# A graph network on one core: extra matmuls behind the edge sums, and fewer waits on scatters and gathers

## The chip, the cores and the metric

The kernel runs on one core of a Trainium2 chip. The metric is the device time of one execution in microseconds (us). The core has five engines that run beside one another: TensorE (PE; its weight loads are listed as PEld), VectorE (DVE), ScalarE (ACT), GpSimd (POOL) and SyncE (SP). They wait for one another on semaphores that the program names.

## The reference, cut to what matters

The input is a graph of 3125 nodes with 256 features and 50000 edges, `src` and sorted `dst`. Eight blocks follow one another: graph layer and mixer, feed-forward layer, and so on. Six times the kernel must compute a sum over edges, once in a GCN and five times in GAT layers:

```python
out = jax.ops.segment_sum(alpha[:, :, None] * h[src], dst, num_segments=n)
```

Here `h` is a table of node rows (256 wide, in one GAT layer 512), and `alpha` is the softmax of an attention score per edge and head. The GCN has no `alpha` but factors per node.

## The kernel before

**Sorting the edges.** `sort_edges` computes for each edge its place in a list padded so that each tile of 128 edges belongs to one block of 125 destination nodes. There are 391 groups of 128 edges (FE) and 416 tiles (ET). GpSimd writes one group at a time with an indirect DMA, a scatter, `Scatter.send` (L1759). 265 groups are scattered inside `sort_edges` (L1871 to L1877): a scatter waits until the one two before it has landed, on two semaphores used in turn. The other 126 go out beside the first feed-forward layer (FFN) of `mix0`, in `Scatter.gpsimd` (L1762), with a memset of a scratch tile between two of them. SyncE then waits for all and loads the sorted list (`Scatter.sync`). A stage (`Stage`) ends with a barrier of all engines.

**Attention weights.** `edge_weights` (L2184) computes `alpha` with row loads on SyncE's queue, one-hot matmuls on TensorE (L2276) and products on VectorE (L2348). In three of the GAT layers GpSimd already gathers the first 24, 48 or 40 tiles of the sums that follow (`sums.slots`), each waiting for the one two before it (L2229 to L2234).

**Edge sums.** `EdgeSums` and `aggregate` work tile by tile, 416 tiles. GpSimd gathers 128 rows of the table into a slot of `R` (L2456). ScalarE and VectorE scale them by `alpha` (L2468, L2490), VectorE copies the weights in behind them ("tails", L2485). VectorE also makes one-hot matrices for a batch of TB = 4 tiles at a time (L2474). TensorE multiplies one-hot by rows into one of 5 PSUM banks (L2525; for the 512-wide layer two matmuls, 3 double banks, L2523), and VectorE adds the bank to the accumulator (L2508, L2506). The ring of waits is: a gather waits until TensorE has finished the tile that used its slot (`summed`), an add waits for its tile (`summed`), and a tile waits for the add that frees its bank (`put`). An f32 matmul is two records in the profile.

TensorE's waits before a tile are few: for a batch of 4 it waits once for the last of its preparations, and at each even tile for ScalarE's scaling of that tile and the next (L2513 to L2520).

In the GCN a ranking of the nodes runs on VectorE beside the sums. In the last GAT layer the sums run beside a state scan (`state_scan`, L3036 to L3160): there TensorE has the scan's own matmuls behind each batch of tiles, 2 banks, and 20 slots.

Of the kernel before, what the change touches and what calls it, by code (L numbers as in the profile page):

```python
# [17 lines left out]
P = 125  # L18
# [1730 lines left out]
class Scatter(Idle):  # L1749


    def __init__(self, G, s, later):
        self.G, self.now = G, FE - later
        self.rows, self.place = s.sb("edge_rows", [128, F, 4], I32), s.sb("edge_place", [128, F], I32)
        self.scattered, self.fetched = [s.sem(f"scattered{j}") for j in range(2)], s.sem("fetched")
        self.rest, self.rested = s.sb("rest", [128, 256]), s.sem("rested")

    def send(self, pool, f):
        pool.indirect_dma_start(self.G.sorted[:, :], bass.IndirectOffsetOnAxis(ap=self.place[:, f:f + 1], axis=0),  # L1759
                                self.rows[:, f, :], None).then_inc(self.scattered[f % 2], 16)  # L1760

    def gpsimd(self, pool):  # L1762
        for f in range(self.now, FE):
            self.send(pool, f)
            pool.memset(self.rest[:, :], 0.0).then_inc(self.rested, 1)
            pool.wait_ge(self.rested, f - self.now + 1)

    def sync(self, sp):
        for j in range(2):
            sp.wait_ge(self.scattered[j], 16 * len(range(j, FE, 2)))  # L1770
        sp.dma_start(self.G.edges[:, :, :], self.G.sorted[0:ET * 128, :].rearrange("(p j) w -> p j w", p=128)).then_inc(self.fetched, 16)
        sp.wait_ge(self.fetched, 16)


def sort_edges(nc, G, I, scatter):
# [5 lines left out]
    with Stage(nc) as s:  # L1781
# [32 lines left out]
        with nc.Block() as block:  # L1814
# [41 lines left out]
            @block.gpsimd  # L1856
            def _(pool):
                pool.memset(raw[:, :, :, :], N).then_inc(made, 1)
                scores.gpsimd(pool)
                pool.memset(nothing[:, :], 0.0).then_inc(nothing_made, 1)  # L1860
                pool.memset(fill[:, :, :], 0).then_inc(made, 1)
                pool.wait_ge(made, 2)
                pool.memset(fill[:, :, 1:3].bitcast(F32), -1.0).then_inc(made, 1)
                pool.iota(batch_i[:, :], pattern=[[1, NG]], base=0, channel_multiplier=0).then_inc(made, 1)
                pool.iota(spare_i[:, :], pattern=[[P, T]], base=ET * 128, channel_multiplier=1).then_inc(made, 1)
                pool.memset(late[:, :], 0.0).then_inc(made, 1)
                pool.wait_ge(made, 6)

                pool.affine_select(out=late[:, :], in_=late[:, :], compare_op=ALU.is_ge, fill=float(ET * 128), base=E % 128 - 1,
                                   pattern=[[-128, 2]], channel_multiplier=-1).then_inc(made, 1)  # L1870
                pool.wait_ge(filled, 16)  # L1871
                for f in range(scatter.now):
                    if f % FB == 0:
                        pool.wait_ge(placed, f // FB + 1)
                    if f >= 2:
                        pool.wait_ge(scatter.scattered[f % 2], 16 * (f // 2))
                    scatter.send(pool, f)  # L1877

            @block.tensor
# [304 lines left out]
def edge_weights(nc, G, AL, H, TW, loops, everywhere, sums, spare=None):  # L2184
# [6 lines left out]
    with Stage(nc) as s:  # L2191
# [25 lines left out]
        with nc.Block() as block:  # L2217
            @block.gpsimd
            def _(pool):
                for t in range(T):  # L2220
                    pool.indirect_dma_start(fill[:, :], bass.IndirectOffsetOnAxis(ap=G.first_at[:, t:t + 1], axis=0),
                                            AL[:, t, H:2 * H], None).then_inc(dmoved, 16)
                pool.wait_ge(dmoved, 16 * T)
                for g in range(CT):
                    pool.indirect_dma_start(d0[:, g, :], None, fill[:, :],
                                            bass.IndirectOffsetOnAxis(ap=G.tile_first[:, g:g + 1], axis=0)).then_inc(dgot, 16)
                for g in range(CT):
                    at = g * TT * 128
                    pool.dma_start(dT[:, g, :, :], fill[at:at + TT * 128, :].rearrange("(t q) h -> t q h", t=TT)).then_inc(dload, 16)  # L2229
                if sums:  # L2230
                    for g in range(sums.slots):
                        if g >= 2:
                            sums.landed(pool, g - 2)
                        sums.gather(pool, g)  # L2234

            @block.sync
# [194 lines left out]
class EdgeSums:  # L2431


    def __init__(self, G, s, table, W, H, TW, acc, slots, room=None, bank=0, banks=None, split=None):
        self.G, self.table, self.W, self.H, self.TW, self.acc, self.slots = G, table, W, H, TW, acc, slots
        self.HT = TW.shape[2] if H else 0
        self.WH = W + self.HT
        self.wide = self.WH > 512
        self.bank = bank
        self.banks = banks or (3 if self.wide else 5)  # L2440
        self.C = W // H if H else W
        self.split = split or (0 if H <= 1 else H // 2)
        if room is None:
            self.R = s.sb("R", [128, slots, self.WH])
        else:
            self.R = room[:, 0:slots * self.WH].rearrange("p (u w) -> p u w", u=slots)
        self.hot = [s.sb(f"hot{j}", [128, TB, P]) for j in range(HB)]
        self.got = [s.sem(f"got{j}") for j in range(slots)]
        self.summed, self.put, self.hot_done, self.tails, self.low, self.high = [s.sem("edge_" + x) for x in (
            "summed", "put", "hot", "tails", "low", "high")]  # L2450
# [59 lines left out]
    def tensor(self, pe, g):  # L2510
        u, k, half, b = g % self.slots, g % self.banks, self.WH // 2, g // TB
        hot = self.hot[b % HB][:, g % TB, :]
        if g % TB == 0:  # L2513
            pe.wait_ge(self.low if self.split else self.tails if self.H else self.hot_done, b + 1)
        if not self.H:
            self.landed(pe, g)
        elif g % 2 == 0:
            pe.wait_ge(self.high, g + 2)
        if g >= self.banks:
            pe.wait_ge(self.put, g - self.banks + 1)  # L2520
        if self.wide:
            for a in range(2):
                mm = pe.matmul(self.G.PS[0:P, 2 * k + a, 0:half], hot, self.R[:, u, a * half:(a + 1) * half], start=True, stop=True)  # L2523
        else:
            mm = pe.matmul(self.G.PS[0:P, self.bank + k, 0:self.WH], hot, self.R[:, u, :], start=True, stop=True)  # L2525
        mm.then_inc(self.summed, 1)


def aggregate(nc, G, sums, early=0, own=None, ranking=None):
# [4 lines left out]
    with Stage(nc) as s:  # L2534
        own_here = s.sem("own")
        with nc.Block() as block:
# [41 lines left out]
            def _(pe):  # L2578
                if ranking:
                    ranking.tensor(pe)  # L2580
                for g in range(ET):
                    sums.tensor(pe, g)

# [604 lines left out]
def gnn3(nc, G, I):  # L3188
# [9 lines left out]
    with Stage(nc) as s:  # L3198
# [4 lines left out]
        edge_weights(nc, G, AL, H, TW, False, True, None)  # L3203

        def beside(stage):
            return EdgeSums(G, stage, table, W, H, TW, acc, 20, room, bank=6, banks=2, split=1)
        with Stage(nc) as s2:

            xc, z = s2.sb("xc", [128, KD, NC]), s2.sb("z", [128, KD, NC])
# [161 lines left out]
```

## Time and profile before

| | |
|---|---|
| Median of three runs | 10293.34 us (10290.56 to 10317.65) |
| The profiled execution | 10293.34 us, span of its instructions 10291.6 us |
| Mean granted TensorE clock | 0.764 of 2.4 GHz |
| PE / PEld / DVE | busy 6457.9 / 4026.9 / 5072.5 us |
| ACT / POOL | busy 2679.0 / 3711.5 us |

Busy is the time in which an engine's instructions run; waits, register moves and the issue of DMAs by SyncE are left out. TensorE's records start when the instruction is issued to the array, and their ends are modelled. "x" is a count. Behind an instruction in a timeline stands the idle time of its engine before it and what ended it: an instruction of another engine, a DMA, "issue" (nothing that the profile shows) or "remote" (a releaser that it can't place).

### The profile page before, as it was taken

How to read it: one execution, taken by the hardware profiler on the slowest of the kernel's cores; microseconds unless marked ns; L12 is line 12 of the kernel's file. 1: busy time of each engine (PE TensorE's matmuls, PEld its weight loads, DVE VectorE, ACT ScalarE, POOL GpSimd, SP SyncE). 2: the span in 40 equal slices, each digit the busy share in tenths (PEclk: the TensorE clock that was granted, in tenths of full speed). 3: DMA queues.
4: the chain of work that ended last, by engine and by line, in shares of the span. 5: the costliest groups of instructions: out<-in, count | busy, mean ns of one | idle time of the engine just before them, and what ended most of it. 6: DMA issues, size and time to landing. Idle time of an engine off the chain costs nothing. (4 is left out here: it accounts for less than half of the span.)

```text
span 10291.6 us, 89481 instructions
## 1 busy us (share of the span) xinstructions
PE 6457.9 (63%) x25974; PEld 4026.9 (39%) x25974; DVE 5072.5 (49%) x10547; ACT 2679.0 (26%) x6047; POOL 3711.5 (36%) x3723
## 2 busy tenths in 40 slices
PE   6847455797477545469964553654853677537756
PEld 6723233343455323247743232332442333213334
DVE  7831465222777543621056554446563888543121
ACT  0122000222444123112224431321232555212211
POOL 2626465001366256220044744650121555110111
PEclk5579666899699766679977765666876899768868
DMA  4200233101366233114433324330030222210012
GB/s 108 62 6 10 78 92 78 38 28 39 112 178 179 74 108 90 43 56 164 149 84 94 91 66 127 92 78 2 15 105 28 68 68 67 69 46 8 7 62 78
DMA packets 440685, 758.49 MB, mean 74 GB/s; under 512 B 172573, under 2 KB 268795, under 8 KB 437521
## 3 DMA queue, kind: packets, MB, share of 16 engines
q0 software_dynamic: 182080, 437.26, 15.7%
q1 hardware_dynamic: 239987, 295.32, 9.1%
q10 hardware_dynamic: 18136, 20.19, 0.6%
q8 instruction: 216, 3.54, 0.1%
q14 instruction: 266, 2.18, 0.1%
HBM read 669.59 MB, written 82.56 MB: 73 GB/s over the span
## 5 line engine op out<-in xcount | busy, mean ns | idle before, releaser
L2456 POOL DMA_INDIRECT R<-table,edges x1248 | 1242.0, 995 | 813.8 <-issue 292.9
L2508 DVE TENSOR_TENSOR acc<-acc,PS 125x256 f32 (+3 forms) x1664 | 704.7, 423 | 1206.5 <-PE PS L2525 506.1
L2525 PE MATMUL PS<-R,hot 128*125 128x256 f32 (+1 forms) x1664 | 690.7, 555 | 490.3 <-issue 313.4
L2525 PEld LDWEIGHTS PS<-R,hot 128*125 128x125 f32 x1664 | 383.4, 261 | 797.5 <-issue 635.9
L2468 ACT ACTIVATE R<-R,TW 128x128 f32<-128x128 f32 (+1 forms) x1248 | 494.0, 431 | 672.9 <-DMA R<-table,edges 631.3
L2276 PE MATMUL PS<-S,hotT 125*128 125x100 bf16 (+1 forms) x6240 | 364.1, 219 | 474.7 <-DVE hotT L2383 399.7
L2523 PE MATMUL PS<-R,hot 128*125 128x258 f32 x1664 | 446.3, 420 | 193.1 <-DVE acc L2506 116.3
L2456 POOL DMA_INDIRECT xx<-table,edges x416 | 414.9, 997 | 380.9 <-PE PS L2525 308.1
L2456 POOL DMA_INDIRECT room<-table,edges x416 | 427.8, 1028 | 297.2 <-PE PS L2525 124.5
L2276 PEld LDWEIGHTS PS<-S,hotT 125*128 125x128 bf16 x6240 | 316.4, 113 | 523.1 <-DVE hotT L2383 364.8
L1759 POOL DMA_INDIRECT sorted_edges<-edge_rows,edge_place x391 | 399.5, 1022 | 321.7 <-DVE edge_place L1997 113.5
L2456 POOL DMA_INDIRECT h<-table,edges x416 | 409.2, 984 | 249.5 <-issue 91.3
L2525 PE MATMUL PS<-room,hot 128*125 128x264 f32 x832 | 326.8, 531 | 258.2 <-issue 121.5
L2525 PE MATMUL PS<-h,hot 128*125 128x257 f32 x832 | 330.8, 535 | 236.4 <-issue 136.2
L2523 PEld LDWEIGHTS PS<-R,hot 128*125 128x125 f32 x1664 | 308.3, 201 | 331.0 <-DVE acc L2506 143.8
L2474 DVE TENSOR_TENSOR hot<-iota,edges 128x500 f32<-128x500 f32 x624 | 419.5, 673 | 29.9 <-PEq L71 29.0
L1111 PE MATMUL PS<-H,W 128*128 128x448 f32 x896 | 363.4, 548 | 27.5 <-ACT H L1132 27.5
L944 PE MATMUL PS<-XT,W 128*128 128x256 f32 (+1 forms) x1280 | 346.6, 429 | 37.1 <-DVE XT L984 37.1
L533 PE MATMUL PS<-H,W 128*128 128x448 f32 x896 | 367.6, 539 | 0.0
L2506 DVE TENSOR_TENSOR acc<-acc,PS 125x516 f32 x416 | 287.2, 690 | 162.2 <-PE PS L2523 71.6
L991 DVE TENSOR_TENSOR Y<-PS,B 128x256 f32<-128x256 f32 x96 | 40.8, 424 | 658.1 <-PE PS L952 658.1
L3083 PE MATMUL PS<-X,ident 128*128 128x448 f32 x448 | 221.8, 623 | 210.0 <-DVE hc L3116 142.1
(718 smaller groups left out, 13360.8 us busy)
## 6 DMA issues: line engine op xcount, KB each, us to landing
rowb<-slo_row SPq DMA_DIRECT2D x260, 250.0 KB
W<-in_L_ffn_W1p SPq DMA_DIRECT2D x32, 1024.0 KB
W<-in_L_ffn_W2p SPq DMA_DIRECT2D x32, 1024.0 KB
near<-dst_row SPq DMA_DIRECT2D x98, 256.0 KB
R<-table,edges POOLq DMA_INDIRECT x1248
W<-in_L_ffn_w SPq DMA_DIRECT2D x16, 1024.0 KB
hib<-hi_mask SPq DMA_DIRECT2D x260, 50.0 KB
g<-gate_rows POOLq DMA_DIRECT2D x8, 1568.0 KB
```

The source lines that it names most:

```text
L533: mm = pe.matmul(G.PS[:, 4 + o, 0:CW], W2[:, m, ts(o, 128)], H[:, m % 4, :], start=(m == 0), stop=(m == MH - 1))
L944: mm = pe.matmul(G.PS[:, 2 + m % 4, 0:S], W1[j][:, k, ts(m, 128)], XT[:, k, :], start=(k == 0), stop=(k == KD - 1))
L1111: mm = pe.matmul(G.PS[:, 2 * l + m, 0:CW], W[j][l][:, k, ts(m, 128)], rhs, start=(k == 0), stop=(k == KD - 1))
L1759: pool.indirect_dma_start(self.G.sorted[:, :], bass.IndirectOffsetOnAxis(ap=self.place[:, f:f + 1], axis=0), self.rows[:, f, :], None).the ...
L2276: mm = pe.matmul(PS[:, n % 4, f * TH:(f + 1) * TH], hotT[n % 3][:, ts(f, 128)], S3[:, j, :, :].rearrange("p h t -> p (h t)"), start=(j == ...
L2456: pool.indirect_dma_start(self.R[:, u, 0:self.W], None, self.table[:, :], bass.IndirectOffsetOnAxis(ap=self.G.edges[:, g, 0:1], axis=0)).t ...
L2468: ins = act.activation(self.R[:, u, h * C:(h + 1) * C], self.R[:, u, h * C:(h + 1) * C], ACT.Copy, scale=self.TW[:, g, h:h + 1])
L2474: v.tensor_tensor(self.hot[b % HB][:, :, :], self.G.iota[:, :].unsqueeze(1).to_broadcast([128, TB, P]), self.G.edges[:, b * TB:(b + 1) * T ...
L2506: v.tensor_tensor(to, to, self.G.PS[0:P, 2 * k:2 * k + 2, 0:self.WH // 2], ALU.add).then_inc(self.put, 1)
L2508: v.tensor_tensor(to, to, self.G.PS[0:P, self.bank + k, 0:self.WH], ALU.add).then_inc(self.put, 1)
L2523: mm = pe.matmul(self.G.PS[0:P, 2 * k + a, 0:half], hot, self.R[:, u, a * half:(a + 1) * half], start=True, stop=True)
L2525: mm = pe.matmul(self.G.PS[0:P, self.bank + k, 0:self.WH], hot, self.R[:, u, :], start=True, stop=True)
```

## The change

1. Scatters: one semaphore in place of two, no wait for an earlier scatter in `sort_edges`, no memset between the 126 beside the FFN.
2. `edge_weights`: the early gathers are issued without waiting for one another.
3. `EdgeSums.tensor`: TensorE waits before every tile for the one-hots, the tails, ScalarE's scaling of this tile and VectorE's scaling of the batch, as far as the layer has them. This holds for all six edge sums.
4. `keep_clock`: behind each tile's matmul TensorE issues a matmul of the bf16 identity with a bf16 table of 4 x 125 columns into bank 6, which nobody reads; and 16 of them ahead of the first tile. This is left out in the 512-wide layer (`wide`) and beside the scan (`clock=False`).

```diff
 class Scatter(Idle):
-        self.scattered, self.fetched = [s.sem(f"scattered{j}") for j in range(2)], s.sem("fetched")
-        self.rest, self.rested = s.sb("rest", [128, 256]), s.sem("rested")
+        self.scattered, self.fetched = s.sem("scattered"), s.sem("fetched")
...
         for f in range(self.now, FE):
             self.send(pool, f)
-            pool.memset(self.rest[:, :], 0.0).then_inc(self.rested, 1)
-            pool.wait_ge(self.rested, f - self.now + 1)
...
@@ sort_edges
-                    if f >= 2:
-                        pool.wait_ge(scatter.scattered[f % 2], 16 * (f // 2))
                     scatter.send(pool, f)
@@ edge_weights
                     for g in range(sums.slots):
-                        if g >= 2:
-                            sums.landed(pool, g - 2)
                         sums.gather(pool, g)
@@ EdgeSums
+        self.bank, self.clock = bank, clock and not self.wide
...
     def tensor(self, pe, g):
-        if g % TB == 0:
-            pe.wait_ge(self.low if self.split else self.tails if self.H else self.hot_done, b + 1)
+        pe.wait_ge(self.hot_done, b + 1)
+        if self.H:
+            pe.wait_ge(self.tails, b + 1)
+            pe.wait_ge(self.high, g + 1)
+        if self.split:
+            pe.wait_ge(self.low, b + 1)
         if not self.H:
             self.landed(pe, g)
-        elif g % 2 == 0:
-            pe.wait_ge(self.high, g + 2)
...
         mm.then_inc(self.summed, 1)
+        if self.clock:
+            keep_clock(pe, self.G)
+
+def keep_clock(pe, G):
+    pe.matmul(G.PS[:, 6, 0:4 * P], G.ident_b[:, :], G.iota_b[:, :].unsqueeze(1).to_broadcast([128, 4, P]), start=True, stop=True)
@@ aggregate
+                for _ in range(0 if sums.wide else 16):
+                    keep_clock(pe, G)
                 for g in range(ET):
                     sums.tensor(pe, g)
@@ gnn3
-            return EdgeSums(G, stage, table, W, H, TW, acc, 20, room, bank=6, banks=2, split=1)
+            return EdgeSums(G, stage, table, W, H, TW, acc, 20, room, bank=6, banks=2, split=1, clock=False)
```

## Rows read from the trace of the kernel before

**Rows 1.** The page: TensorE clock in forty slices, tenths of 2.4 GHz.
```profile
...
PEclk5579666899699766679977765666876899768868
...
```

**Rows 2.** Busy us (count) by engine; clock, DMA share, GB/s; edge-sum stages.
```profile
...
1161.70:1773.50 611.80, 337.58 (x832) 199.86 (x832) 334.48 (x714) 0.00 (x0) 406.55 (x416) 0.67 0.34 92
2761.80:3398.00 636.20, 445.96 (x1664) 308.30 (x1664) 465.24 (x726) 288.49 (x832) 424.00 (x416) 0.92 0.62 172
3698.00:4258.50 560.50, 330.44 (x832) 181.49 (x832) 237.97 (x620) 204.65 (x416) 363.09 (x368) 0.67 0.32 87
5511.40:6093.50 582.10, 326.76 (x832) 177.05 (x832) 303.08 (x724) 240.37 (x832) 404.33 (x392) 0.70 0.35 94
6362.90:6930.50 567.60, 352.93 (x832) 183.52 (x832) 239.65 (x620) 205.47 (x416) 372.91 (x376) 0.67 0.34 93
7996.00:8826.00 830.00, 609.72 (x1658) 307.97 (x1656) 710.94 (x1169) 438.66 (x1564) 415.44 (x417) 0.93 0.24 66
...
```

**Rows 3.** Timeline of GpSimd: start, us, instruction, idle before it.
```profile
...
3937.87 0.95 POOL L2456 DMA_INDIRECT h<-table,edges  x1 [0.31 <-issue]
...
3945.00 0.94 POOL L2456 DMA_INDIRECT h<-table,edges  x1 [3.98 <-remote]
...
```

**Rows 4.** Timeline of VectorE in the same stretch.
```profile
...
3939.95 0.42 DVE L2508 TENSOR_TENSOR acc<-acc,PS 125x257 f32 x1 [4.48 <-remote]
3944.87 0.42 DVE L2508 TENSOR_TENSOR acc<-acc,PS 125x257 f32 x1 [4.50 <-remote]
3945.51 0.42 DVE L2508 TENSOR_TENSOR acc<-acc,PS 125x257 f32 x1 [0.21 <-DVE acc L2508]
...
```

**Rows 5.** Timeline of TensorE in the same stretch.
```profile
...
3935.53 1.22 PE L2525 MATMUL PS<-h,hot 128*125 128x257 f32 x2 [3.77 <-issue]
3940.52 1.19 PE L2525 MATMUL PS<-h,hot 128*125 128x257 f32 x2 [3.77 <-issue]
...
```

**Rows 6.** TensorE, line 2525, from the stage start to 3935 us.
```profile
...
3698.00:3935.00 237.00, 131.39 (x346) 73.03 (x346) 0.67 0.32 92
...
```

**Rows 7.** VectorE on line 2508 (adds) in the same stretch.
```profile
...
3698.00:3935.00 237.00, 71.06 (x168) 0.67 0.32 92
...
```

**Rows 8.** Waits of VectorE, third edge-sum stage: total, times, longest.
```profile
...
DVE acc L2508 <- remote: 144.4, 51, 5.2
DVE acc L2508 <- PE PS L2525: 113.3, 129, 2.4
...
```

**Rows 9.** Waits of VectorE for the edge sums beside the scan.
```profile
...
DVE xx L2508 <- PE PS L2525: 58.5, 30, 4.5
...
```

**Rows 10.** GpSimd, line 1759, in the sort and beside the FFN.
```profile
...
158.50:586.50 428.00, 275.59 (x265) 0.50 0.20 54
833.00:1041.00 208.00, 123.95 (x126) 0.91 0.06 16
...
```

**Rows 11.** Timeline of VectorE at the end of the sort.
```profile
...
562.91 0.18 DVE L2067 CAST first_at<-spare 125x25 int32<-125x25 f32 x1
...
```

**Rows 12.** Timeline of GpSimd behind the sort.
```profile
...
590.82 2.21 POOL L114 TENSOR_TENSOR xs<-xx 128x448 f32<-128x448 f32 x2 [4.38 <-SPq L108]
...
```

**Rows 13.** Timeline of GpSimd behind the first FFN.
```profile
...
1040.76 2.21 POOL L114 TENSOR_TENSOR xs<-a 128x448 f32<-128x448 f32 x2 [6.36 <-SPq L108]
```

**Rows 14.** Timeline of VectorE at the end of the first FFN.
```profile
...
1012.43 1.09 DVE L575 TENSOR_TENSOR a<-b,Y 128x896 f32<-128x896 f32 x1
...
```

**Rows 15.** VectorE, line 2348: with early gathers, then without.
```profile
...
5354.00:5421.00 67.00, 26.07 (x46) 0.80 0.58 163
5421.00:5488.00 67.00, 21.45 (x38) 0.76 0.25 72
...
```

**Rows 16.** Timeline of TensorE in the sort: bf16 matmuls of 128 columns.
```profile
...
494.35 0.67 PE L1912 MATMUL PS<-ident_b,dst_lo 128*125 128x128 bf16 x4
...
```

**Rows 17.** Groups by line and shape: the same matmul, busy us and mean ns.
```profile
...
L1912 PE MATMUL PS<-ident_b,dst_lo 128*125 128x128 bf16 x392 | 65.7, 323 | 10.0 <-DVE dst_lo L2019 9.5 <-issue 0.4
...
```

**Rows 18.** Line 2525 in GCN: min/median/max ns, first and last start.
```profile
...
L2525 PE MATMUL PS<-R,hot x832: 379/631/790, 1171.3 to 1773.3; 128*125 128x256 f32 x167
...
```

More of the change, by code:

```diff
@@ L1754, in __init__ @@
         self.rows, self.place = s.sb("edge_rows", [128, F, 4], I32), s.sb("edge_place", [128, F], I32)
-        self.scattered, self.fetched = [s.sem(f"scattered{j}") for j in range(2)], s.sem("fetched")
-        self.rest, self.rested = s.sb("rest", [128, 256]), s.sem("rested")
+        self.scattered, self.fetched = s.sem("scattered"), s.sem("fetched")
     def send(self, pool, f):
         pool.indirect_dma_start(self.G.sorted[:, :], bass.IndirectOffsetOnAxis(ap=self.place[:, f:f + 1], axis=0),
-                                self.rows[:, f, :], None).then_inc(self.scattered[f % 2], 16)
+                                self.rows[:, f, :], None).then_inc(self.scattered, 16)
     def gpsimd(self, pool):
@@ L1764, in gpsimd @@
             self.send(pool, f)
-            pool.memset(self.rest[:, :], 0.0).then_inc(self.rested, 1)
-            pool.wait_ge(self.rested, f - self.now + 1)
     def sync(self, sp):
-        for j in range(2):
-            sp.wait_ge(self.scattered[j], 16 * len(range(j, FE, 2)))
+        sp.wait_ge(self.scattered, 16 * FE)
         sp.dma_start(self.G.edges[:, :, :], self.G.sorted[0:ET * 128, :].rearrange("(p j) w -> p j w", p=128)).then_inc(self.fetched, 16)
@@ L2431, with __init__ @@
 class EdgeSums:
-    def __init__(self, G, s, table, W, H, TW, acc, slots, room=None, bank=0, banks=None, split=None):
+    def __init__(self, G, s, table, W, H, TW, acc, slots, room=None, bank=0, banks=None, split=None, clock=True):
         self.G, self.table, self.W, self.H, self.TW, self.acc, self.slots = G, table, W, H, TW, acc, slots
@@ L2438, in __init__ @@
         self.wide = self.WH > 512
-        self.bank = bank
+        self.bank, self.clock = bank, clock and not self.wide
         self.banks = banks or (3 if self.wide else 5)
```

## The prediction

> **What bounds the kernel now.** I read the page first, for the span and the granted clock; then the busy time of each engine in the six edge-sum stages; then, inside one of them, the waits and the instructions in order of time on three engines; last, the places where the scatters run. The page's clock line moves between 5 and 9 tenths for most of the span [rows 1]: TensorE is often at its lower level. The stages [rows 2] are, in order, GCN, the 512-wide GAT layer, three more GAT layers of 256, and the sums that run beside the scan. In the four 256-wide stages outside the scan (first, third, fourth, fifth: 611.8, 560.5, 582.1 and 567.6 us, together 2322) no engine is full: TensorE 55 to 62%, VectorE 42 to 55%, GpSimd 65 to 69%. The granted clock is 0.67 to 0.70 there, and 0.92 and 0.93 in the other two.
>
> GpSimd is the nearest to a bound. One gather costs it 0.95 us and at least 0.30 us to the next [rows 3], and it issues 368 to 416 in each of these stages. The rest of its time it waits for TensorE to free a slot.
>
> Why TensorE frees slots late is the point. Read [rows 3 to 5] together. VectorE waits 4.5 us before each add, while TensorE, which ran 1.2 us for its last tile, waits 3.8 us for a bank that such an add frees. Counting to 3935 us gives 346 TensorE records, two a tile, so 173 tiles, and 168 adds [rows 6, 7]: TensorE is five tiles, all its banks, ahead. So the add at 3939.95 needs a tile whose records ended long before, and it starts 4.4 us after the newest tile began. The add finds the tile's semaphore not yet raised; I call this a late completion. After the add at 3944.87 the next one starts with only 0.21 us between: the backlog is gone at once. The waits of this stage add up to 113 us for TensorE and 144 us for a releaser that the profile can't name [rows 8]; I put both down to late completions. Beside the scan, where other matmuls follow each group of tiles, the same waits are 58.5 us for the same 416 tiles [rows 9], at clock 0.93 [rows 2].
>
> **The change, part by part.** (1) Scatter in the sort. 265 scatters take 428 us, 275.6 of it busy [rows 10]; the waits for an earlier scatter go. Without them: 275.6 + 265 x 0.30 = 355 us, so GpSimd ends at 158.5 + 355 = 514 us in place of 586.4. VectorE's last instruction is at 562.9, ends 563.1 [rows 11], and does not hang on a scatter: it becomes the end. The next stage starts 4.4 us after GpSimd's end [rows 12]. Gain 586.4 - 563.1 = 23 us. Bounds: 0 if scatters land no faster than now (GpSimd then stalls on its ring), 23 as VectorE is next.
>
> (2) Scatter beside the first FFN. 126 scatters with 126 memsets run to 1034.4 us; VectorE ended at 1013.5 [rows 10, 13, 14]. Without memsets: 124.0 + 126 x 0.30 = 162 us from 833, so 995 us, and the fetch of the edges behind it (it fits between 1034.4 and the next stage at 1040.8, 6.4 us) ends by 1002. The FFN becomes the end: 1013.5 + 4.4 = 1017.9 in place of 1040.8, gain 23 us. Bounds 0 (the 126 stay slow) and 23.
>
> (3) Early gathers in edge_weights, 24 to 48 of them, no longer wait for the second last. They are hidden: with gathers in flight the stage made 46 steps in 67 us, without 38 in 67 [rows 15]. If the denser transfers delayed the row loads I bound it by a tenth of three 67 us stretches, 20 us; I take 0, the nearer row.
>
> (4) More waits on TensorE: up to five a tile in place of two. What they name (one-hots, tails, both scalings) was already required in batches, so nothing new is waited for; behind them on the queue stand only the next tiles. Between two adds VectorE passes its waits in 0.21 us [rows 4], so three more that are already met cost TensorE at most 0.3 us a tile, and it idles over 38% of the four stages. Cost 0. The 512-wide stage and the scan get this part alone; TensorE's idle time there is 190 us in the first, and 416 x 0.3 = 125 us fits in it. Bounds: 125 us if none of that were hidden in the 512-wide stage, and a gain of as much if the new order of waits (a tile waits for its own scaling, not its neighbour's) evens it out.
>
> (5) keep_clock. One bf16 matmul of 500 columns behind each of 4 x 416 tiles. The nearest row has four of 128 columns in 0.67 us with a record of 0.32 us [rows 16, 17], so 0.12 us each at the 1.2 GHz level; by columns 0.45 us, and 0.23 at 2.4 GHz. Bounds: 0.12 (columns free) and 0.45. At 2.4 GHz TensorE needs 0.77 + 0.23 = 1.0 us a tile, below GpSimd's 1.28, so it is covered; without that cover it would cost 1664 x 0.23 = 383 us. What it gives: TensorE is kept busier, so I expect the upper level, and a tile is followed at once by another matmul, as beside the scan. Then GpSimd paces the stage. Its floor is its busy time [rows 2] + 0.30 x count + 9.6 us, the time from the first gather (1161.7) to the first tile (1171.3) [rows 18], as the drain at the end, + 3 us until its first slot in the later three:
> GCN 406.6 + 124.8 + 9.6 = 541, gain 71; GAT 512-to-256 363.1 + 110.4 + 12.6 = 486, gain 74; GAT with four heads 404.3 + 117.6 + 12.6 = 535, gain 47; last GAT 372.9 + 112.8 + 12.6 = 498, gain 69. Sum 261 us.
> The 16 warm-up matmuls take 16 x 0.45 = 7 us at the lower level; in GCN they lie under the 9.6 us, in the other three they delay the first tile and its slot by about 5: -15. Late completions will not all go: I leave 15 us a stage (a quarter of the 58.5 beside the scan), -60. Left: 186 us. Bounds: 261 and, if the extra matmul changes nothing, -15.
>
> Sum: 23 + 23 + 0 + 0 + 186 = 232 us. The profiled execution is itself the median of the three runs, 10293.3 us (span 10291.6), so 10293 - 232 = 10061, said as 10060 us.
>
> A granted clock of 0.67 means that about two thirds of the 2322 us ran at the lower level [rows 2], 1530 us. The Trainium skill (TensorE: Matmul & The Clock Gate, section HAM oscillation — how this bites in real kernels) charges half of such time as the penalty: an estimate of 766 us, three times my 261. The row decides, as TensorE idles over 38% and the gathers' floor caps the gain at 261. By the same page, section Back-to-back issue gap, the extra matmul is an estimated 0.42 us cold and 0.21 us warm, and the sum would be the same.
>
> **The rivals.** A, the forecast: the late completions mostly go. For it: the stage beside the scan. Against: that stage also has two banks and other work, so the matmuls behind may not be the reason.
> B: the clock rises, late completions stay in half. Then half of 261, less 15: 115; 10293 - 46 - 115 = 10132 us.
> C: keep_clock does nothing, as TensorE's own speed is not the bound: 10293 - 46 + 15 = 10262 us; for it, that TensorE idles 38% or more even now.
> D, slower: completions stay as late and each extra matmul stands in front of the next tile. In the stretches where add, slot and tile wait for one another in a ring, the period grows by 0.45 us. About half of 1664 tiles are in such stretches (in the third stage 180 of 416 adds wait for TensorE or the unnamed releaser [rows 8]): 832 x 0.45 = 374 us, of which GpSimd's buffered slots may hide a third: 250. 10293 - 46 + 15 + 250 = 10512 us. It decides once the ring's growth passes 31 us, that is above 0.04 us in 832 tiles: so the sign hangs on whether the ring is broken, not on the price. The Trainium skill (same page, section The mechanism in the part on packing small matmuls) has matmuls start and end in strict program order, so by it the extra one does stand in front, which is D. Beside the scan the trace shows extra matmuls in the queue with fewer waits, not more [rows 9].
> E: scatters do not speed up (a ring or the landing is the limit) and keep_clock does nothing: 10293 + 15 = 10308 us, the same within measurement.
>
> **How the numbers follow.** A 0.55, B 0.15, C 0.08, D 0.15, E 0.07. A alone runs from 9985 (all of 261, -15 and 46: 10001, less a further 15 if single waits help) to 10110 (a third of the gain of part 5 lost). Within 0.3%, about what a measurement can tell here, is 10262 to 10324. Faster: A, B, most of C: 0.75; same: E and some of C: 0.10; slower: D, 0.15. The range that leaves out no more than 2 in 10 is 9975 to 10270: it takes in A, B and C and stops short of E and D.
>
> **What would show it.** The sort ends with a VectorE instruction and not with a scatter, and the stage behind the first FFN starts 46 us earlier than 1040.8, at about 995 us. Clock above 0.9 in the four stages, their lengths about 505 to 560 us; GpSimd's idle before a gather at 0.30 us nearly throughout; VectorE's waits for TensorE and the unnamed releaser below 60 us a stage. The 512-wide stage and the scan unchanged within 10 us. Wrong if the clock line rises and the waits stay (B), if the clock stays near 0.67 (C), or if the stages pass 600 us (D).

## The result

The changed kernel takes 10682.89 us (median of three runs, 10681.89 to 10693.84) against 10293.34 us: a ratio of 1.0372, 95% interval 1.0353 to 1.0391. It is 390 us slower where 10060 us was forecast. The sign was wrong, and so were all the gains.

The page of the changed kernel shows the clock that I had hoped to raise. It rises a little, from a mean of 0.764 to 0.773, and the kernel is slower all the same [rows 1].

```profile
span 10685.8 us, 95917 instructions
...
PEclk5558877799779857769996776677787799868968
```

Its six edge-sum stages, in the order and the columns of [rows 2]:

```profile
1436.00:2042.00 606.00, 385.87 (x1245) 227.39 (x1245) 332.37 (x708) 0.00 (x0) 401.21 (x410) 0.76 0.34 91
3042.00:3672.00 630.00, 437.64 (x1663) 307.81 (x1664) 462.92 (x723) 285.26 (x824) 419.64 (x409) 0.92 0.61 172
4012.00:4578.00 566.00, 374.17 (x1248) 228.99 (x1247) 236.73 (x614) 200.08 (x406) 356.41 (x368) 0.76 0.33 86
5858.00:6447.00 589.00, 383.56 (x1248) 221.64 (x1247) 299.70 (x717) 233.82 (x809) 402.61 (x392) 0.77 0.34 93
6752.00:7323.00 571.00, 377.00 (x1247) 228.79 (x1246) 235.76 (x614) 200.96 (x406) 369.84 (x376) 0.75 0.34 92
8395.00:9215.00 820.00, 610.35 (x1652) 306.22 (x1652) 705.26 (x1159) 435.09 (x1553) 406.81 (x412) 0.93 0.25 67
```

The windows run from a stage's first tile to its last here, so compare lengths from the first to the last start of a record of the edge sums, before and after: 601.9 to 606.2, 627.1 to 629.6, 559.0 to 565.8, 579.7 to 588.9, 565.9 to 571.0, 820.5 to 820.2 us. That is 28 us more where I had forecast 261 less. The granted clock of the four stages went from 0.67-0.70 to 0.75-0.77.

The rest lies between the stages. The time ahead of GCN's first tile went from 1171.3 [rows 18] to 1436.5 us, 265 us more. The three stretches with early gathers (ahead of the third, fourth and fifth stage) went from 301.5 to 340.8, from 1255.0 to 1279.8 and from 271.1 to 305.9 us, 99 us more. 265 + 99 + 28 = 392, of 394 us by which the span grew.

In the sort the last scatter ended at 627.8 us, where 514 was forecast (586.4 before). Beside the FFN GpSimd did what the forecast said and the others did not. GpSimd's line with the scatters, beside the FFN, and then TensorE there (rows that begin with its long idle times):

```profile
995.00:1159.00 164.00, 121.39 (x126) 0.65 0.06 15
```

```profile
1047.99 3.36 PE L533 MATMUL PS<-H,W 128*128 128x448 f32 x4 [16.03 <-issue]
1070.39 3.36 PE L533 MATMUL PS<-H,W 128*128 128x448 f32 x4 [19.04 <-issue]
1103.99 3.36 PE L533 MATMUL PS<-H,W 128*128 128x448 f32 x4 [26.13 <-issue]
...
1137.59 3.30 PE L533 MATMUL PS<-H,W 128*128 128x448 f32 x4 [16.65 <-issue]
1159.99 1.12 PE L533 MATMUL PS<-H,W 128*128 128x448 f32 x1 [17.60 <-issue]
```

The 126 scatters took 164 us (162 forecast; 201 with the memsets, 833.1 to 1034.1). TensorE idled 16 to 26 us five times while they ran, and the stage's last matmul started at 1302 us, in place of 1010. The last scatter ended at 1158.8 us; one gap of 6.4 us followed at 1171.9, and none behind it in this FFN. The same stands in edge_weights, where the early gathers run (VectorE, waits in the stretch ahead of the third stage):

```profile
DVE prod L2340 <- remote: 60.6, 5, 28.1
```

One wait of 28.1 us for a releaser that the profile can't name. And in the third stage the two waits of [rows 8] read

```profile
DVE acc L2500 <- remote: 196.7, 52, 5.6
DVE acc L2500 <- PE PS L2519: 73.8, 65, 3.9
```

270.5 us together, 257.7 before: the late completions stayed.

The trace also records when semaphores are raised, though not every raise. That puts the late completions beyond an inference from waits. In the third stage of the kernel before it has 332 raises of the semaphore that TensorE raises after each tile, and 147 of them come over 0.4 us behind the end of the newest tile, up to 5.3 us. Of VectorE's raises (198, adds) and ScalarE's (268, scalings) in the same stage none does.

**The theory that I tested, S.** Indirect transfers that GpSimd issues close together make TensorE's completions late: its matmuls have run, but its semaphore is raised many us afterwards. Whatever makes GpSimd pause lets them through. So the waits and memsets that the change takes out had been keeping the neighbours running, and the late completions in the edge sums come from the gathers, not from TensorE. Rivals: the traffic of small transfers in itself (T), contention with GpSimd's instructions (C), and for part 5 the price of the extra matmul (D of the prediction).

### The profile page after: what moved, and what is told of

Read it like the earlier page. It is cut to its first block and busy times, and to the rows that moved or that the text cites. A ratio compares the mean times of both kernels' runs of the same rounds, so it can differ in the third digit from the quotient of the medians.

```text
span 10685.8 us, 95917 instructions
## 1 busy us (share of the span) xinstructions
PE 6666.1 (62%) x27702; PEld 4202.5 (39%) x27702; DVE 5067.1 (47%) x10547; ACT 2678.2 (25%) x6047; POOL 3649.9 (34%) x3597
## 5 line engine op out<-in xcount | busy, mean ns | idle before, releaser
L2519 PE MATMUL PS<-R,hot 128*125 128x256 f32 (+1 forms) x1664 | 644.8, 476 | 418.0 <-issue 203.4
L2527 PE MATMUL PS<-iota_b,ident_b 128*128 128x500 bf16 x1728 | 764.7, 449 | 5.7 <-PEq L71 5.7
L2519 PEld LDWEIGHTS PS<-R,hot 128*125 128x125 f32 x1664 | 361.6, 234 | 683.1 <-issue 520.3
L2517 PEld LDWEIGHTS PS<-R,hot 128*125 128x125 f32 x1664 | 307.8, 202 | 333.7 <-issue 294.5
L2340 DVE TENSOR_TENSOR prod<-PS,hib 128x400 f32<-128x400 f32 (+1 forms) x520 | 230.3, 443 | 310.6 <-PE PS L2268 116.0
```

The costliest lines, as they stand in the source:

```text
L2527: pe.matmul(G.PS[:, 6, 0:4 * P], G.ident_b[:, :], G.iota_b[:, :].unsqueeze(1).to_broadcast([128, 4, P]), start=True, stop=True)
```

## The experiments

All are edits of the kernel before (E15 of the changed one). Ratios are to the kernel before, timed on the same chip; its median there was 10263.99 us (E1 to E4), 10260.93 (E5 to E8), 10266.33 (E9 to E12) and 10308.06 us (E13 to E15). E5, E9 and E10 have one run each.

**E1, parts 1 and 2 alone**

```diff
-                    if f >= 2:
-                        pool.wait_ge(scatter.scattered[f % 2], 16 * (f // 2))
                     scatter.send(pool, f)
...
             self.send(pool, f)
-            pool.memset(self.rest[:, :], 0.0).then_inc(self.rested, 1)
-            pool.wait_ge(self.rested, f - self.now + 1)
```

> The kernel before with parts 1 and 2 of the change alone (no wait for an earlier scatter in the sort, no memset between the 126 scatters beside the FFN). Theory S: indirect DMAs that GpSimd issues without a pause hold back TensorE's semaphores, so whatever runs beside them crawls. The GCN's first tile came 265 us later in the changed kernel; all of that should be here: about 10560 us. Rival K: the loss belongs to the extra matmuls or waits on TensorE and the scatters only shift it; then this is near my prediction for these parts, 10293 - 46 = 10247 us.

Measured: 10488.59 us, ratio 1.0220 (1.0202 to 1.0237). The sort says why, in the same 100 us of the kernel before, of E1 (with one row of GpSimd's timeline behind it) and of E11 (below); columns as in [rows 2].

```profile
250.00:350.00 100.00, 83.31 (x532) 80.92 (x532) 86.09 (x379) 15.95 (x27) 61.01 (x57) 0.50 0.26 70
```

```profile
250.00:350.00 100.00, 44.69 (x285) 43.42 (x285) 46.19 (x202) 8.36 (x14) 56.45 (x56) 0.50 0.15 38
```

```profile
257.62 1.14 POOL L1759 DMA_INDIRECT sorted_edges<-edge_rows,edge_place  x1 [13.54 <-DVE edge_place L1993]
```

```profile
250.00:350.00 100.00, 53.65 (x340) 52.17 (x340) 56.23 (x240) 9.55 (x16) 79.53 (x137) 0.50 0.17 47
```

GpSimd issued 57 scatters in these 100 us before and 56 in E1: no more. But before they were spread; in E1 they come in bursts of 28, one each 1.26 us, and then GpSimd waits 13.5 us for VectorE's next places. TensorE did 532 matmuls before and 285 in E1. So the same number of scatters costs TensorE half its speed when they stand close together, and the slower sort then feeds GpSimd no faster. (In E11 the count 137 holds 69 scatters.) The recorded semaphores say the same: from 160 to 540 us 13 of 273 raises of TensorE come over 0.4 us late before (at most 3.0 us), 66 of 177 in E1 (at most 20.3), and none of VectorE or ScalarE in either.

**E2, part 3 alone**

```diff
                     for g in range(sums.slots):
-                        if g >= 2:
-                            sums.landed(pool, g - 2)
                         sums.gather(pool, g)
```

> The kernel before with part 3 alone (the 24 to 48 early gathers don't wait for one another). Theory S: the three attention stages lose what they lost in the changed kernel, 39 + 25 + 35 = 99 us, so about 10390 us, and only while the gathers are being issued. Rival T: the loss is transfer time, row loads queued behind 6 MB of gathered rows; then the row loads themselves land later. If neither, 10293 us.

Measured: 10350.65 us, ratio 1.0077 (1.0057 to 1.0097). VectorE's waits ahead of the third stage, first of the kernel before, then of E2:

```profile
DVE prod L2348 <- remote: 5.0, 4, 3.6
```

```profile
DVE prod L2346 <- remote: 58.9, 4, 28.0
```

My price for this part was 0, with a bound of 20. It is 87 us. Four waits for a releaser that the profile can't name are 58.9 us of VectorE's waiting here, and the stretch grew from 299.0 us (E4, on the same chip) to 333.9.

**E3, parts 4 and 5, and E4, part 4 alone** (the diff of the change shows both)

> The kernel before with parts 4 and 5 alone (waits before each tile, and the extra matmuls). From the lengths of the edge-sum stages in the changed kernel, theory S gives +28 us, 10321 us: TensorE is faster but its semaphores are still held back by the gathers, so the stages keep their pace and pay the 16 warm-up matmuls. The theory of my prediction (completions are pushed out by a matmul behind them) gives 10293 - 186 = 10107 us.

> The kernel before with part 4 alone (waits before each tile). Expected within 10 us of 10293: the waits name work that is already done. If the sum of the small losses of the changed kernel's edge sums comes from the waits and not from the extra matmuls, 10315 us.

Measured: E3 10283.69 us, ratio 1.0025 (1.0016 to 1.0034); E4 10258.33 us, 0.9998 (0.9986 to 1.0009). The waits are free, as forecast. keep_clock costs 25 us (E3 less E4). Its third stage:

```profile
3699.00:4253.00 554.00, 376.84 (x1244) 226.64 (x1242) 235.93 (x614) 199.51 (x405) 361.80 (x368) 0.75 0.33 88
```

The clock is 0.75, and 0.69 in E4 (0.67 in the kernel before), and the stage is as long as in E4: 554.8 and 554.1 us. The lag from the end of a tile's records to its add, a mean over the stage's 416 tiles that I worked out from the trace, is 4.2 us, and 5.0 before.

**E5, a bench of transfers beside later FFNs**

```diff
+    for j, part in enumerate(self.parts):     # GpSimd, beside an FFN
...
+        pool.indirect_dma_start(to, None, self.G.sorted[:, :], bass.IndirectOffsetOnAxis(ap=self.G.edges[:, i, 0:1], axis=0))   # "gather"
+        pool.dma_start(to, self.G.sorted[i * 128:(i + 1) * 128, :])       # "plain"; "sp": the same from SyncE
+        pool.memset(...); pool.wait_ge(self.made, made)                    # "memset", and behind each gather of "gather_rest"
```

> The kernel before, with extra transfers beside two later FFNs in which GpSimd has nothing to do (their results are not used). Each part is 24 transfers of 128 rows of 16 bytes, the size of one edge scatter: in the FFN at 9626 us of the profile before, one after another, indirect gathers with no pause, memsets without any transfer, plain transfers issued by GpSimd, and indirect gathers with a memset and its wait behind each; in the FFN at 9275 us, plain transfers issued by SyncE, then indirect gathers by GpSimd with no pause. Theory S (indirect transfers that GpSimd issues with no pause hold back TensorE's semaphore increments): TensorE's busy share in the unpaused indirect parts falls to under half of what it is beside the memsets and beside the paused gathers, and SyncE's transfers cost nothing; plain transfers from GpSimd tell whether the indirect form matters (open). Rival T (the transfers themselves, small and many, are what slows): SyncE's part slows TensorE as much as GpSimd's unpaused part. Rival C (contention of GpSimd's instructions with the other engines): the memsets slow it too. Time by S: 30 to 60 us above before; by C and T more.

Measured: 10285.04 us. TensorE ran without a gap while the first 20 unpaused gathers were issued, then (TensorE, and ScalarE, which waits for the first eight of the sixteen matmuls):

```profile
9626.25 6.18 PE L522 MATMUL PS<-cat,W 128*128 128x448 f32 x16
9642.17 3.35 PE L533 MATMUL PS<-H,W 128*128 128x448 f32 x4 [9.75 <-ACT H L554]
```

```profile
9641.49 1.16 ACT L554 ACTIVATE H<-PS,zero 128x448 f32<-128x448 f32 x2 [17.41 <-DMA hib<-hi_mask]
```

Eight of sixteen matmuls had run by 9629.3, and ScalarE starts 12 us later (the DMA that is named is of another stage, so it is not the releaser). The last gather was issued at 9636.67. Only the unpaused kind did this, but with 24 of a kind it began as the stretch ended, and in the other FFN it cost 3 us. That told little between the rivals, so the bench was made longer.

**E9, the longer bench** (60 plain, 40 unpaused gathers, 70 from SyncE; in the other FFN 40 gathers with a short memset behind each)

> The kernel before with longer extra work beside the same two later FFNs: in the one at 9626 us, 60 plain transfers issued by GpSimd (one each 0.53 us, about 32 us), then 40 unpaused indirect gathers (1.26 us each, 50 us), then 70 plain transfers issued by SyncE (0.47 us each, 33 us), all of 128 rows of 16 bytes; in the one at 9275 us, 40 indirect gathers with the memset of 64 columns behind each. In the first bench the first stall came 17 gathers after the start, so 24 of a kind were too few. Theory S, now with a delay that builds up: TensorE runs without a break beside the plain transfers and SyncE's, starts to wait for ACT some 17 to 20 gathers into the unpaused part, with completions about 10 us late, and never waits beside the paused gathers. Rival T (transfers of any kind): the plain ones, which come twice as often, stall TensorE as well. Cost of the unpaused part by S: about 30 us of idle TensorE.

Measured: 10315.05 us. The four stretches in the order plain, unpaused gathers, SyncE, paused gathers (columns as in [rows 2]); then TensorE in the second.

```profile
9620.00:9652.00 32.00, 32.00 (x82) 16.01 (x81) 1.28 (x2) 4.44 (x7) 31.89 (x60) 0.94 0.12 5
9654.00:9704.00 50.00, 27.59 (x73) 13.41 (x71) 2.55 (x4) 3.17 (x5) 37.93 (x40) 0.85 0.06 2
9705.00:9740.00 35.00, 30.93 (x78) 15.69 (x79) 1.28 (x2) 5.07 (x8) 0.00 (x0) 0.89 0.14 5
9272.00:9331.00 59.00, 59.00 (x158) 29.75 (x158) 9.65 (x13) 12.61 (x20) 47.98 (x80) 1.00 0.05 2
```

```profile
9675.46 1.77 PE L533 MATMUL PS<-H,W 128*128 128x448 f32 x4 [1.65 <-ACT H L554]
9677.06 6.18 PE L522 MATMUL PS<-cat,W 128*128 128x448 f32 x16
9709.07 3.36 PE L533 MATMUL PS<-H,W 128*128 128x448 f32 x4 [25.83 <-issue]
```

TensorE is busy for all of the first and the fourth stretch and for 27.6 of 50 us in the second; the 4 us missing in the third are the end of the gap that the gathers had opened. The plain transfers come more than twice as often, and the DMA engines are busier with them (0.12 and 0.14 against 0.06): rival T falls for transfers of this size, and C with it, as GpSimd is busier in the first stretch than in the second. What counts is indirect transfers one each 1.26 us; at 1.41 us, with 0.17 us of memset between, the same transfers cost nothing. The paused ones ran in another FFN than the unpaused ones, but E8 (below) repeats the comparison in one place: beside the first FFN, 126 scatters one each 1.44 us leave no gap over 1 us in TensorE's work, and one each 1.27 us (E1) leave gaps of up to 26 us. This shows cause and effect for part 2; for part 1 it is E1 and E11 that do.

The recorded semaphores show what the gap of 25.83 us is. The first eight matmuls of the row at 9677.06 end at 9679.86; their semaphore is raised at 9708.36, and ScalarE, which waits for it, starts at 9708.38. TensorE had issued eight more matmuls by then, so it was not short of instructions.

The profile's 0.95 us for such an instruction is not the transfer: the DMA share is 0.06 while GpSimd is busy for 38 of 50 us. That agrees with the Trainium skill (Perfetto Trace Analysis, section DMA Instruction — SWDGE (GPSIMD)), by which the profiler ends such an instruction when GpSimd has written its last descriptor. The same skill (DMA: Bandwidth & Descriptors, section SWDGE vs HWDGE vs iDMA) has GpSimd write descriptors to rings in SBUF, and transfers of SyncE not touch that path. SyncE's 70 opened no gap, which agrees; but GpSimd's own plain transfers opened none either, so the path alone is not the cause.

**E6 and E7, a pause in the edge sums**

```diff
                 for g in range(early, ET):
                     sums.gather(pool, g)
+                    pool.memset(sums.rest[:, :], 0.0).then_inc(sums.rested, 1)      # 64 columns; E7: two, every 4th gather
+                    pool.wait_ge(sums.rested, g - early + 1)
```

> A memset of 64 columns and a wait for it behind each gather of the six edge-sum stages. Theory S: the pause lets TensorE's increments through, late completions go, and GpSimd sets the pace with 0.96 + 0.10 + 0.30 = 1.36 us a tile: GCN 602 to 576 us, the third stage 559 to 515, the fourth 580 to 546, the last GAT 566 to 513, together 156 us less, so about 10,110 us against 10,264. Rival: the pace of 1.43 us comes from the ring of slots, banks and adds, whatever GpSimd does between gathers; then the pause lies inside waits that GpSimd has anyway, the stages keep their lengths, and the time is 10,250 to 10,290 us. If a pause as short as 0.10 us more is not enough for the increments, the same.

> Two such memsets with their waits behind every fourth gather only: a pause of 0.8 us each 5.5 us, the same mean pace of 1.38 us a tile. Theory S: TensorE's increments come through in one burst per pause, at most 5.5 us late; five banks are then just filled, so the gain is that of the pause behind each gather or somewhat less (10,110 to 10,200 us). Rival (the ring): no change, 10,250 to 10,290 us.

Measured: E6 10259.5 us, ratio 1.0000 (0.9990 to 1.0010); E7 10290.08 us, 1.0026 (1.0015 to 1.0038). Neither gave the gain. The edit reaches five of the six stages: the gathers beside the scan are issued elsewhere (e12's expectation, too, counts that stage in, but its edit doesn't reach it). Against E8, on the same chip, the third stage fell from 556 to 537 and 536 us, but the 512-wide one grew by 16 and 18, and the fourth by 42 in E7. In E6's third stage completions are still late, the lag is 4.0 us:

```profile
DVE acc L2509 <- PE PS L2526: 189.7, 178, 2.4
DVE acc L2509 <- remote: 56.0, 36, 3.8
```

So 1.39 us a gather is too dense here, where 1.41 us was enough beside an FFN (with rows of 16 bytes there, 1 KB here). That left S unproven for the edge sums.

Counting adds that start over 0.4 us after both the tile and VectorE were ready shows more. In the 512-wide stage they fall from 38 of 416 (E8) to 5 and 4 (E6, E7), in the fourth from 106 to 135 and 5, in the fifth from 143 to 115 and 30. So pauses of GpSimd alone can remove late adds. But the 512-wide stage and E7's fourth became longer all the same (E7's fourth 616.2 us, E8's 574.5): fewer late adds did not mean a shorter stage. Nor is it the traffic: the 512-wide stage moves twice the bytes of the third (172 and 87 GB/s [rows 2]) and has 48 late adds before, the third 135.

**E10, two pauses behind each gather**

> Two memsets of 64 columns, each with its wait, behind each gather of the edge sums: one gather each 1.70 us instead of 1.39 (one memset) or 1.25 (none). Late adds in the third stage cost VectorE 245 us before and 190 us with one memset. Theory S with a limit between 1.39 and 1.97 us a gather (beside the scan, at 1.97 us, they cost little): the late adds go to under 50 us a stage, and GpSimd alone sets the pace, 416 x 1.70 + 12 = 719 us for GCN and about 640 to 680 us for the three GAT stages; the whole kernel takes about 470 us more, 10,730. Rival (late completions come from something on TensorE or the banks, not from GpSimd's pace): the late adds stay near 190 us a stage.

Measured: 11197.31 us, as a gather now comes each 1.88 us (1.70 forecast) and GpSimd sets the pace: GCN 415 x 1.88 = 780 us, 780.7 measured. What the run was for is the waits of the third stage and one tile of GCN, on TensorE and then on VectorE:

```profile
DVE acc L2509 <- PE PS L2526: 451.2, 354, 4.8
DVE acc L2509 <- DVE acc L2509: 7.2, 34, 0.2
DVE acc L2509 <- issue: 2.0, 9, 0.3
```

```profile
1500.75 1.21 PE L2526 MATMUL PS<-R,hot 128*125 128x256 f32 x2 [0.64 <-DMA R<-table,edges]
```

```profile
1502.11 0.42 DVE L2509 TENSOR_TENSOR acc<-acc,PS 125x256 f32 x1 [1.43 <-PE PS L2526]
```

The tile's records end at 1501.96 and its add starts at 1502.11. The releaser without a name is gone, and the mean lag is 0.48 us in the third stage and 0.54 in GCN (before: 4.95 and 5.37). Adds that start over 0.4 us after both tile and VectorE were ready: 4 and 3 of 416, 135 and 102 before; in the other three stages 6, 5 and 3 (48, 118 and 168 before). In the fourth stage the mean lag is 5.67 us and in the 512-wide one 3.44, as VectorE itself reaches its adds late there, so the mean lag alone does not tell a late completion. Of 401 recorded raises of TensorE's semaphore in the third stage none is late. Nothing was changed in the programs of TensorE or VectorE. So it is the pace of GpSimd's gathers that decides whether completions are late; E10 spaces out the tiles and their transfers with it, and E6 and E7 are what shows that pauses alone do it.

Beside the scan the kernel before has a gather each 820 / 416 = 1.97 us, 9 late adds and a lag of 1.6 us, which fits the small [rows 9]. Most gathers there stand 1.26 us apart as well, but never more than 8 in a row, with pauses of 3.3 us between them (median); in the other five stages the longest rows are 12 to 30. That stage differs in other ways too, so this is a reading.

**E8, a shorter memset beside the first FFN, and E11, the same in the sort as well, where it takes the place of the landing wait**

```diff
-        self.rest, self.rested = s.sb("rest", [128, 256]), s.sem("rested")
+        self.rest, self.rested = s.sb("rest", [128, 64]), s.sem("rested")
...
-                    if f >= 2:
-                        pool.wait_ge(scatter.scattered[f % 2], 16 * (f // 2))
                     scatter.send(pool, f)
+                    pool.memset(scatter.rest[:, :], 0.0).then_inc(scatter.rested, 1)
+                    pool.wait_ge(scatter.rested, f + 1)
```

> Beside the first FFN the memset behind each scatter has 64 columns in place of 256: a scatter each 1.36 us in place of 1.57. Theory S with a pause that need not be long: TensorE keeps its full speed, the scatters end about 27 us earlier, the FFN becomes the end, and the time falls by about 23 us. If the pause must have a length between 0.10 and 0.33 us for the increments to pass, the FFN slows and the time rises by 50 to 230 us. Rival (the transfers' rate and not the pause): slower in proportion to the rate, between nothing and 230 us, about 230 x (1.57 - 1.36) / (1.57 - 1.26) = 155 us.

> The kernel with the short rest beside the FFN, and in the sort each scatter followed by the same memset of 64 columns and its wait in place of the wait for the landing of the one two before. The time before GCN's first tile is 1171.3 us in the kernel before, 1182 us in most of its variants, 1436 without any pause. Theory S (1.39 us a scatter lets TensorE's completions through): the sort ends with VectorE, as I had forecast for the kernel changed, and the time falls by up to 23 us beside the 18 us of the short rest: 10,220 against 10,261. Rival (the pause in the sort is too short, or landing waits kept something else in step): no faster than the short rest alone, 10,242, or slower.

Measured: E8 10242.54 us, ratio 0.9985 (0.9974 to 0.9997), 18 us less, and less than 0.3%; E11 10312.17 us, 1.0049 (1.0034 to 1.0065). The longest gap in TensorE's work beside E8's 126 scatters is

```profile
994.46 1.77 PE L533 MATMUL PS<-H,W 128*128 128x448 f32 x4 [0.94 <-ACT H L554]
```

In the sort 1.4 us a scatter is too dense: TensorE does 340 matmuls in the 100 us shown under E1, between 285 and 532. The closer together the scatters stand, the fewer matmuls. Of the recorded raises of TensorE from 160 to 540 us 171 of 224 are late, up to 8.7 us: more of them than in E1, each shorter.

**E12 and E13, the pauses put together**

```diff
                     sums.gather(pool, g)
+                    if sums.H and not sums.wide:
+                        pool.memset(sums.rest[:, :], 0.0).then_inc(sums.rested, 1)
+                        pool.wait_ge(sums.rested, g - early + 1)
```

> The kernel of the run before this one, and the memset of 64 columns with its wait behind each gather of the three 256-wide GAT stages outside the scan and of the stage beside the scan. With a rest behind every gather the third stage took 537 us instead of 556 to 559 and the last GAT 549 instead of 552 to 566; the 512-wide stage, which then grew by 15 us, keeps its gathers without a rest. Theory S: the gains add to those in front: 10,220 - 20 - 5 = 10,195 us. Rival: the gains in single stages were scatter of runs, 10,220.

> The kernel before with the short rest beside the FFN (10,242 against 10,261 us alone) and the memset of 64 columns with its wait behind each gather of the GAT stages of 256 columns; the sort as before. In the run before, with the same rests but a slower sort, the third stage took 540 us and the last GAT 548, against 556 and 559 with the short FFN rest alone. Theory S: 10,242 - 16 - 11 = 10,215 us. Rival (the third stage's gain is lost elsewhere): 10,240.

Measured: E12 10274.25 us, 1.0014 (1.0003 to 1.0025); E13 10300.87 us, 0.9994 (0.9981 to 1.0008). E13's third stage took 563.6 us, with a lag of 5.1 us: the shortening that E6, E7 and E12 showed on two other chips was not there. No version clearly beats the kernel before.

**E14, a pause for the early gathers in place of the landing wait, and E15, the changed kernel without keep_clock**

> The kernel before with each early gather in edge_weights followed by a memset of 64 columns and its wait in place of the wait for the landing of the second last. The gaps ahead of the three GATs are 299 + 1255 + 267 us with the landing wait, 334 + 1273 + 303 us without any pause. Theory S, spacing alone counts: 1.39 us a gather is too dense (the sort lost 50 us with it), dense enough to lose part of the 87 us: 20 to 60 us slower than before. Rival L (the landing of the second last itself must be awaited, as only then are the rings empty): the loss is the whole 87 us. Rival 0: any pause is enough, no change.

> The changed kernel without keep_clock's matmuls (parts 1 to 4 of the change stay). keep_clock with the new waits cost 20 us alone. If the parts add up: 225 + 87 = 312 us above before, 10,575 us. If the 58 us that are missing from the sum come with keep_clock's presence, it is the same 10,575; if they come from the interplay of the scatters and the early gathers or the waits, about 10,625 us.

Measured: E14 10380.3 us, ratio 1.0063 (1.0048 to 1.0077); E15 10660.68 us, 1.0336 (1.0321 to 1.0351). VectorE ahead of the third stage in E14:

```profile
DVE prod L2348 <- remote: 56.3, 13, 7.2
```

As much waiting as in E2, but in 13 waits of at most 7 us in place of 4 of up to 28. The cost, 0.0063, can't be told from E2's 0.0077. A short pause makes the late completions shorter and more frequent; with the landing wait they took 5.0 us.

E15 puts keep_clock's share at 1.0372 - 1.0336 = 0.0036, an estimate of 37 us with some 25 us either way; the two medians themselves differ by 22. The parts alone come to 0.0220 + 0.0077 + 0.0025 = 0.0322 of the 0.0372, with intervals that come to some 35 us taken together, so the missing 50 us are only just outside them. Where they come from stays open. By the traces 15 us lie ahead of GCN's first tile (1435.1 us in E15, 1419.9 in E1), where parts 3 to 5 have not begun. E1 had kept the two semaphores of the scatters, and the time ahead of that tile moved between 1171.3 and 1202.6 us in kernels whose edits touch nothing there. An interplay of the parts is not shown.

## Why the prediction was wrong

- **What bounds it now.** Right that completions are late in the edge sums. Wrong in their cause. I read that TensorE's newest tiles had nothing behind them, and that the scan's stage had other matmuls; the other difference, the pace of the gathers, stood in [rows 2] (830 and 611.8 us for 416 of them, 2.00 and 1.47 us each) and I did not divide. E10 slows the gathers alone, to 1.88 us each, and the late completions go. This also puts the floor in doubt: at 1.39 us a gather (E6) completions are still late, and the floor stood on 1.28. That the pace settles where gathers and late completions hold each other is my reading, and no run isolates it.
- **Part 1, sort scatters, -23 us.** This and the next step failed by sign. The term "VectorE becomes the end at 563" took VectorE's schedule as fixed. It ended at 750.3 in the changed kernel, as TensorE's results reached it late.
- **Part 2, FFN scatters, -23 us.** GpSimd's new time was right within 2 us (164 against 162). "The FFN becomes the end" was right too, but at 1302 and not at 1013.5. Parts 1 and 2 together: +225 us in E1, of 232 us that I had forecast as the whole gain.
- **Part 3, early gathers, 0.** +87 us in E2. I had bounded the harm by row loads and looked at VectorE's step count [rows 15], where the gathers were spaced by their landing waits; that row could not speak for unspaced ones.
- **Part 4, waits, 0.** Right: 0.9998 in E4.
- **Part 5, keep_clock, -186 us.** Measured +25 us alone, and 22 to 37 us within the change. The clock rose to 0.75-0.77, not above 0.9. My 261 us of floor gain is nil in every stage. For the 16 warm-up matmuls I had taken 5 us ahead of each of three stages, 15 in all; E3 is 8.6 us longer than E4 there.
- **The rivals.** C had keep_clock's part right in kind (10262 forecast with gains of 46 us that weren't there). D's sign was right, which is luck, as E3 refutes its mechanism: a slower ring would have added 250 us, and E3 is 25 us above E4. No rival had a transfer of GpSimd slow an engine that it shares no buffer with, and none priced what a removed pause might have been protecting.
- **The row that should have warned.** [Rows 3 to 5] allow this reading as well: the add at 3939.95 had waited, GpSimd then stood still 3.98 us until 3945.00, and within that pause the add at 3944.87 started and the backlog went. I read the burst as the backlog ending, not as the effect of GpSimd's pause. The row can't decide it, as that gather itself waited for a tile to free its slot.

What stays open: what in the chip couples the two. The runs show that the form of transfer and its spacing decide, not where the increments wait; an indirect transfer from another engine was not run. Open too is why a spacing that is enough beside an FFN (1.41 us) is not in the sort or in the edge sums. Only the 64-column pause was tried in all three, and two of them in the edge sums.

## What to carry to other kernels

A pause on a queue that looks idle may be what keeps its neighbours on time. Before taking it out, ask in which rows the same instruction already runs without it, and what the other engines do there. When two stages differ in a symptom, divide out every rate that differs between them, not only the one that fits the remedy; here one division of rows already read would have pointed at GpSimd. And a run that slows the suspect (E10, over 900 us slower) can show a cause where gentler ones (E6, E7) leave it in doubt by their times.

## What was unexpected in the hardware

- Unpaused indirect transfers of GpSimd (128 rows of 16 bytes, one each 1.26 us) delay TensorE's semaphore by 10 us and more, up to 26 us of idle TensorE, from about the 20th in a row on. In the FFN of E1 matmul groups behind that point start at 1060.62, 1071.82, 1094.21, 1116.62 and 1139.02 us, one step of 11.2 and three of 22.4; in the changed kernel the steps are 22.4, 33.6, 11.2, 22.4 and 22.4, from 1047.99 on. All are multiples of 11.2 us.
- Only TensorE's completions were seen late. In the sort of E1 66 of 177 recorded raises of its semaphores come over 0.4 us late; of VectorE's 278 and ScalarE's 38 none does.
- Plain transfers of the same size, from GpSimd each 0.53 us or from SyncE each 0.47 us, do nothing of the kind.
- The granted clock went from 0.69 (E4) to 0.75 (E3) in a stage with one more matmul a tile, and the stage's length did not change (554.1 and 554.8 us).
